# A twelve-stage decoder kernel: weights loaded a stage ahead, keys and values computed at other places, and three parts written as engine loops

**Trace summary.** How to read it: one execution, slowest core, us unless ns; L and a number is a source line. 1 busy time by engine, 2 the same in 40 slices (tenths; PEclk the granted TensorE clock), 3 DMA queues, 4 the chain that set the end, 5 groups by cost and what they waited for, 6 DMA issues and landing times. The chain is left out here.

```text
span 2864.6 us, 47826 instructions
## 1 busy us (share of the span) xinstructions
PE 2414.8 (84%) x18018; PEld 1803.7 (63%) x18020; DVE 1421.5 (50%) x2892; ACT 1151.9 (40%) x2783; POOL 692.3 (24%) x774
## 2 busy tenths in 40 slices
PE   5969729999696969899999799996879998998953
PEld 4857616667474967756665488884555567867832
DVE  3757511113464867631112366665665727327457
ACT  3548502224575625322222333334635534123234
POOL 3646340004354421040002122122101013103114
PEclk9989759999898989899999899997999999998976
DMA  4000241114000000242113400002000022102000
GB/s 148 2 23 2 108 179 49 44 41 180 16 2 6 1 19 2 93 173 81 45 45 127 150 1 1 1 1 89 1 1 1 1 89 76 43 1 67 23 32 30
DMA packets 60862, 142.90 MB, mean 50 GB/s; under 512 B 9998, under 2 KB 42638, under 8 KB 55441
## 3 DMA queue, kind: packets, MB, share of 16 engines
q1 hardware_dynamic: 54494, 123.05, 12.4%
q0 software_dynamic: 6144, 16.79, 1.8%
HBM read 97.21 MB, written 42.60 MB: 49 GB/s over the span
## 5 line engine op out<-in xcount | busy, mean ns | idle before, releaser
L3518 POOL TENSOR_TENSOR l3x_Pn<-l3x_Pn,l3x_fac 128x616 f32<-128x616 f32 (+2 forms) x96 | 70.4, 763 | 294.9 <-DVE l3x_fac L3556 294.9
L1479 DVE TENSOR_TENSOR l1f_work<-l1f_work,l1f_psU 128x512 f32<-128x512 f32 x55 | 37.8, 687 | 188.3 <-PE l1f_psU L1250 188.3
L1940 POOL TENSOR_TENSOR l2a_Pn<-l2a_Pn,l2a_rden 128x1024 f32<-128x1024 f32 x32 | 60.1, 1900 | 277.6 <-DVE l2a_rden L2181 277.6
L1479 DVE TENSOR_TENSOR l0f_work<-l0f_work,l0f_psU 128x512 f32<-128x512 f32 x39 | 26.8, 688 | 183.6 <-PE l0f_psU L1250 183.6
L1347 ACT ACTIVATE l1f_work<-l1f_psG 128x512 f32<-128x512 f32 x55 | 32.8, 597 | 192.3 <-PE l1f_psG L1243 192.3
L1266 PE MATMUL l1f_psY<-l1f_W,l1f_hT 128*128 (+1 forms) x440 | 104.2, 380 | 0.8 <-ACT l1f_hT L1353 0.8
L780 ACT ACTIVATE l1a_att_Pn<-l1a_att_psS,l1a_att_nmx 128x128 f32<-128x128 f32 x256 | 92.0, 421 | 1.7 <-DVE l1a_att_nmx L870 1.7
L780 ACT ACTIVATE l0x_Pn<-l0x_psS,l0x_nmx 128x128 f32<-128x128 f32 x256 | 92.0, 421 | 0.9 <-DVE l0x_nmx L870 0.9
L1266 PEld LDWEIGHTS l1f_psY<-l1f_W,l1f_hT 128*128 128x128 f32 x440 | 80.5, 190 | 16.7 <-issue 8.2
L614 POOL TENSOR_TENSOR l1a_att_Pn<-l1a_att_Pn,l1a_att_rden 128x512 f32<-128x512 f32 x64 | 66.6, 1041 | 72.1 <-DVE l1a_att_rden L877 72.1
L1184 POOL DMA_INDIRECT l1f_X<-results_by_expert,l1f_row x16 | 15.5, 970 | 281.1 <-DMA results_by_expert<-l1f_Y 276.5
(11 more groups left out here) (770 smaller groups left out, 7135.9 us busy)
## 6 DMA issues: line engine op xcount, KB each, us to landing
l1f_W<-in_l1f_w SPq DMA_DIRECT2D x9, 1536.0 KB, 22.1
l0f_W<-in_l0f_w SPq DMA_DIRECT2D x8, 1536.0 KB, 17.6
keys<-l0f_W SPq DMA_DIRECT2D x4, 2048.0 KB, 7.2
l3x_K<-keys SPq DMA_DIRECT2D x16, 512.0 KB, 5.6
values<-l1f_W SPq DMA_DIRECT2D x15, 512.0 KB, 3.1
rows_by_expert<-zeros SPq DMA_DIRECT2D x1, 4992.0 KB, 24.4
l0f_X<-rows_by_expert SPq DMA_DIRECT2D x39, 128.0 KB, 2.1
results_by_expert<-l0f_Y SPq DMA_DIRECT2D x39, 128.0 KB, 1.7
```

The costliest lines, as they stand in the source:

```text
L1479: nc.vector.tensor_tensor(h[n % 2], sg[n % 2], psU[:, :], ALU.mult).then_inc(h_ready, 1)
L1940: nc.gpsimd.tensor_tensor(part, part, rden[b % 2][:, 8 * u:8 * u + 8].unsqueeze(2).to_broadcast([P, 8, P]), ALU.mult)\
L3518: nc.gpsimd.tensor_tensor(v, v, fac[n % 3][:, s * HH:(s + 1) * HH].unsqueeze(2).to_broadcast([P, HH, SEG[s]]), ALU.mult)\
```

**Starting point.**

- profiled execution: 2866.34 us, its span 2864.6 us
- instructions: 47826
- TensorE, VectorE, ScalarE, GpSimd busy: 2414.8, 1421.5, 1151.9, 692.3 us
- TensorE's granted clock, mean: 0.923 of full speed
- TensorE busy in 375 to 400 us (rows are scattered): 0.00 of 25 us
- the last 24 of the 96 key units: 693.8 to 709.6 us
- TensorE busy in 1600 to 1625 us (end of the second experts): 11.13 of 25 us
- TensorE busy in 2800 to 2825 us (last stage): 4.04 of 25 us

**Reference program.**

```python
# layer 1, attention: norms, attention and scan
h = rmsnorm(x, norm1_w)                      # x * rsqrt(mean(x * x) + EPS) * w
x = x + attention(h @ qkv_w.T) @ o_w.T       # causal, 16 heads of 16
h2 = rmsnorm(x, norm2_w)
x = x + selective_scan(h2, in_w, out_w, A_log, Bp_w, Cp_w, dt_w, dt_b, gate_w)

# layers 0 and 1, feed-forward: 8 experts, the best 2 per token (layer 1 has a shared expert too)
g = silu(einsum('th,ehi->tei', xf, gate_w))
u = einsum('th,ehi->tei', xf, up_w)
combined = einsum('tei,eih,te->th', g * u, down_w, w)
out = shared + combined

# layer 3, cross attention: keys and values of three segments (77, 16 and 35 tokens) of the context
k, v = ctx_t @ Wk, ctx_t @ Wv                # and Wk_ip, Wv_ip on ctx_i, Wk_ap, Wv_ap on ctx_a

# layer 3, feed-forward: quantised to 8 bits with the extremes of the whole tensor
def _affine_quantize(x):
    amin, amax = (jnp.min(x), jnp.max(x))
    scale = jnp.maximum((amax - amin) / 255.0, 1e-08)
    zp = jnp.clip(jnp.round(-amin / scale) + QMIN, QMIN, QMAX)
    return jnp.clip(jnp.round(x / scale) + zp, QMIN, QMAX), scale, zp
def _sym_quantize(w):
    scale = jnp.maximum(jnp.max(jnp.abs(w)) / 127.0, 1e-08)
    return jnp.clip(jnp.round(w / scale), -127.0, 127.0), scale
def _qlinear(x, W, b):
    xq, sx, zx = _affine_quantize(x)
    wq, sw = _sym_quantize(W)
    return einsum('bsh,oh->bso', xq - zx, wq) * (sx * sw) + b
out = _qlinear(gelu(_qlinear(layernorm(x), W1, b1)), W2, b2)

x = x + attention_or_ffn(layernorm(x), ...)  # each of the twelve sublayers
```

**Patch.** The weights of both attentions of layer 0, of the scan and of the cross attention of layer 1 are loaded during the stage before theirs; the block-diagonal constants of the scan are laid out ahead instead of being built on the chip. The layer norm in place and the rms norms, once regions of their own, are parts of the causal attention and of the scan. In the first experts' stage 72 of the 96 key units are computed right after the routing, in a loop of three turns on TensorE and ScalarE, and stored in halves; the value tiles of the third segment follow the last 24 keys there, and the second experts' stage keeps the values of the other two segments. The shared tiles of layer 1 run as a loop of five turns of two tiles, and read their rows through a ScalarE copy. The value tiles are a loop on ScalarE. The constants of the kernel attention are computed in the stage before it, the weights of the last feed-forward are quantised on GpSimd in the last cross attention. In the last stage the largest and smallest element over the partitions are found with two small transposes and a VectorE reduction instead of a reduction on GpSimd, and scaling, clipping and rounding are shared out anew.

```diff
+class Loads(Region):
+
+
+    def __init__(self, nc, G, tag, parts):
+        super().__init__(nc, tag)
+        self.loaded, self.t, self.loads = self.sem("loaded"), {}, []
+        for name, shape, dt, src in parts:
+            self.t[name] = self.sb(name, shape, dt)
+            self.loads.append((self.t[name][:, :], src, self.loaded))
+        G.held.append(self)
+
+    def count(self):
+        return 16 * len(self.loads)
+
+
+def attention_loads(nc, G, A, tag):
+
+    parts = [(n, [P, DC * D], F32, A[f"{tag}_{n}"]) for n in ("Wq", "Wk", "Wv", "Wo")]
+    if tag == "l0a":
+        parts += [("bo", [P, D], F32, A["l0a_bo"])]
+    if tag == "l0x":
+        parts += [("bq", [P, DC], F32, A["l0x_bq"]), ("bk", [P, DC], F32, A["l0x_bk"]), ("bv", [P, D], F32, A["l0x_bv"]),
+                  ("bo", [P, D], F32, A["l0x_bo"]), ("m8", [P, NB * P // 4], U32, A["mask_bc"])]
+    if tag == "l1a":
+        parts += [("norm", [P, DC], F32, A["l1a_norm"])]
+    if tag == "l1x":
+        parts += [("m8", [P, NB * P // 4], U32, A["maskT"]), ("nbias", [P, 1], F32, A["nbias_bc"])]
+    return Loads(nc, G, tag + "_w", parts)
+
+
+def load_early(nc, G, tag, L):
+
+    G.ready[tag] = L
+    G.ahead = G.ahead + L.loads
+
+
+def close_stage(G, R):
+
+    if G.ready:
+        R.close()
+    else:
+        held, G.held = G.held[::-1], []
+        R.close(*held)
+
...
+        for dst, src, sem in G.ahead:
+            sp.dma_start(dst, src).then_inc(sem, 16)
+        sp.dma_start(G.ctxT[:, :], A["ctxT"]).then_inc(G.context_loaded, 16)
         sp.wait_ge(s_zero, 1)
         sp.dma_start(G.XS.rearrange("(t p) d -> p t d", p=P), G.zeros[:, :].unsqueeze(1).to_broadcast([P, NT, D])).then_inc(G.xs_zeroed, 16)
-        sp.wait_ge(s_ctx, 16)
+        if not G.ahead:
+            sp.wait_ge(G.context_loaded, 16)
...
+    early = tag in G.ready
+    L = G.ready.pop(tag) if early else attention_loads(nc, G, A, tag)
+    wq, wk, wv, wo = (L.t[n] for n in ("Wq", "Wk", "Wv", "Wo"))
+    loads, loaded, NL = ([] if early else L.loads) + G.ahead, L.loaded, L.count()
+    if G.next == "l0x":
+        load_early(nc, G, "l0x", attention_loads(nc, G, A, "l0x"))
+        loads = loads + G.ahead
+    G.ahead = []
     R = Region(nc, tag)
...
+        def save(g):
+            xg = slice(g * GB * D, (g + 1) * GB * D)
+            nc.scalar.activation(saved[:, xg], G.x[:, xg], ACT.Copy).then_inc(saved_ready, 1)
+
+        nc.scalar.activation(std[:, :], variances(G), ACT.Sqrt, bias=G.neg1e5[:, 0:1]).then_inc(std_ready, 1)
+        if normed == "rms":
+            save(0)
+            act.wait_ge(ms_ready, 1)
+            nc.scalar.activation(rt[:, :], ms[:, :], ACT.Sqrt, bias=eps[:, 0:1]).then_inc(root_ready, 1)
+            save(1)
         act.wait_ge(loaded, NL)
...
+        def normalise_layer(b):
+            dve.wait_ge(saved_ready, b // GB + 1)
+            xb = G.x[:, b * D:(b + 1) * D]
+            nc.vector.tensor_scalar(xb, xb, G.mv[:, b * 2:b * 2 + 1], rstd[:, b:b + 1], ALU.subtract, ALU.mult).then_inc(layer_ready, 1)
+
...
+            for b in range(3):
+                normalise_layer(b)
+            dve.wait_ge(root_ready, 1)
+            step.do(nc.vector.reciprocal(G.rrms[:, :], rt[:, :]))
+        normalise(0)
+        normalise(1)
...
+            if normed == "rms" and 3 <= i + 4 < NB:
+                normalise_layer(i + 4)
...
+        ck = W[:, GB * IN3:2 * GB * IN3] if keys else xn
+        wv = {g: W[:, 2 * GB * IN3:2 * GB * IN3 + DC * IN3] if keys else xT[:, g * DC * IN3:(g + 1) * DC * IN3] for g in values}
+        Vs = [W[:, (3 * keys * GB + i) * IN3:(3 * keys * GB + i + 1) * IN3] for i in range(2)]
+        value_tiles = [t for t in VALUE_TILES if t[0] in values]
...
+        def store_keys(n):
+            sp.wait_ge(kk_taken, FREE + (n + 1) * HU)
+            half = G.KD[n // 2].rearrange("p (b h m) -> p b h m", b=GB, h=2)[:, :, n % 2, :]
+            sp.dma_start(half, halves[n % 2].rearrange("p (b m) -> p b m", b=GB)).then_inc(kk_stored[n % 2], 16)
...
+            for n in range(2 * EARLY):
+                store_keys(n)
         sp.wait_ge(scattered, 16 * 2 * NB)
+        if keys:
+            sp.wait_ge(kk_stored[0], 16 + 16 * EARLY)
...
+        def early_keys(g):
+            for u, (s, j) in enumerate(by_half):
+                pe.wait_ge(kk_taken, g * (2 * HU) + (u + 1))
+                for c in range(DC):
+                    ins = nc.tensor.matmul((psG, psU, psH, psY)[u % FREE][:, 0:GB * SEG[s]], wk[s][:, c * IN3 + j * P:c * IN3 + (j + 1) * P],
+                                           G.ctxT[:, bass.ds(g * GT + c * NB * P, GT)].rearrange("p (b k) -> p b k", b=GB)[:, :, SEG0[s]:SEG0[s] + SEG[s]],
+                                           start=(c == 0), stop=(c == DC - 1))
+                ins.then_inc(kk_done, 1)
+
+        count()
+        if keys:
+            pe.wait_ge(kw_loaded, 16 * 3)
+            with pe.Fori(0, EARLY) as g:
+                early_keys(g)
+            pe.wait_ge(kk_taken, FREE + 2 * HU * EARLY)
+        if shared:
+            for n in range(LOOP[0]):
+                gate(n)
+                if n >= 1:
+                    transpose_h(n - 1)
+                up(n)
+                if n >= 1:
+                    down(n - 1)
+            with pe.Fori(0, (LOOP[1] - LOOP[0]) // 2) as t:
+                for i in range(2):
+                    n = t * 2 + (LOOP[0] + i)
+                    gate(n, LOOP[0] + i)
+                    transpose_h(n - 1, LOOP[0] + i - 1)
+                    up(n, LOOP[0] + i)
+                    down(n - 1, LOOP[0] + i - 1)
+        for n in range(LOOP[1] if shared else 0, NALL + 1):
             if n == max(NS - 2, 0):
...
+        def copy_rows(n, first=None):
+            first = n if first is None else first
+            if first >= 2:
+                act.wait_ge(u_done, n - 1)
+            else:
+                act.wait_ge(xT_ready, NB)
+            nc.scalar.activation(XT[first % 2][:, :], xT[:, bass.ds(n * D, D)], ACT.Copy).then_inc(XT_ready, 1)
...
+            with act.Fori(0, EARLY) as g:
+                for u, (s, j) in enumerate(by_half):
+                    if u % HU == 0:
+                        act.wait_ge(kk_stored[u // HU], g * 16 + 16)
+                    act.wait_ge(kk_done, g * (2 * HU) + (u + 1))
+                    nc.scalar.activation(halves[u // HU].rearrange("p (b j k) -> p j b k", b=GB, k=P)[:, j % (IN3 // P // 2), :, SEG0[s]:SEG0[s] + SEG[s]],
+                                         (psG, psU, psH, psY)[u % FREE][:, 0:GB * SEG[s]].rearrange("p (b k) -> p b k", b=GB), ACT.Copy)\
+                        .then_inc(kk_taken, 1)
...
+            with act.Fori(0, (LOOP[1] - LOOP[0]) // 2) as t:
+                for i in range(2):
+                    silu(t * 2 + (LOOP[0] + i), LOOP[0] + i)
+                    take_hT(t * 2 + (LOOP[0] + i - 1), LOOP[0] + i - 1)
+                    copy_rows(t * 2 + (LOOP[0] + i + 2), LOOP[0] + i + 2)
...
+            def take_values(n, m, i, round_):
+                act.wait_ge(vv_stored[i], round_ * 16 + 16)
                 for q in range(2):
-                    act.wait_ge(vv_done, 2 * n + q + 1)
-                    nc.scalar.activation(Vs[n % 2][0:m, q * 512:(q + 1) * 512], (psG, psU, psH, psX[0])[2 * (n % 2) + q][0:m, :], ACT.Copy)\
-                        .then_inc(vv_taken, 1)
+                    act.wait_ge(vv_done, n * 2 + (q + 1))
+                    nc.scalar.activation(Vs[i][0:m, q * 512:(q + 1) * 512], value_banks[2 * i + q][0:m, :], ACT.Copy).then_inc(vv_taken, 1)
+
+            with act.Fori(0, VL // 2) as t:
+                for i in range(2):
+                    take_values(t * 2 + i, P, i, t)
+            for n, (s, r0, m) in enumerate(value_tiles):
...
+            with dve.Fori(0, (LOOP[1] - LOOP[0]) // 2) as t:
+                for i in range(2):
+                    product(t * 2 + (LOOP[0] + i), LOOP[0] + i)
+                    take_y(t * 2 + (LOOP[0] + i - 1), LOOP[0] + i - 1)
...
+def scan_loads(nc, G, A):
+
+    parts = [(n, [P, size], F32, A["l1s_" + n]) for n, size in (("in", DC * SC), ("gate", DC * SC), ("dtw", P), ("dtb", 1), ("out", D), ("Alog", ST),
+                                                             ("norm", DC), ("B", ST * P), ("C", ST * P))]
+    return "scan", Loads(nc, G, "scan_w", parts)
...
+def kernel_attention_constants(nc, G, dve, step):
+
+    R = G.l3a
+    w, bias3, part, partb, b3, diag = R.w, R.bias3, R.part, R.partb, R.b3, R.diag
+    dve.wait_ge(R.loaded, 16 * len(R.loads))
+    for c in range(DC):
+        for k in range(5):
+            wd = w[:, c * 5 * D + k * D + c * P:c * 5 * D + k * D + (c + 1) * P]
+            step.sig(nc.vector.tensor_tensor(wd, wd, G.ident[:, :], ALU.add))
...
+def quantised_weights(nc, G, A):
+
+    R = Region(nc, "l3f_w")
+    R.w1q, R.wext, R.wtop, R.sw, R.isw = R.sb("w1q", [P, 2048], BF16), R.sb("wext", [P, 2]), R.sb("wtop", [P, 2]), R.sb("sw", [P, 2]), R.sb("isw", [P, 2])
```

(102 more changed lines are left out.)

772 lines of the change are left out of this document (372 added, 400 removed).

**Estimate beforehand.** TensorE, busy 84% of the span, was taken as the bound, so only its idle stretches could pay; 14 + 12 + 29 + 8 + 16 + 18 + 37 = 134 us, less about 8, gave 126: 2744 us, range 2712 to 2782.

**Effect.** Change in run time: -3.4%.

The changed kernel takes 2770.49 us (median of 4 runs, 2764.22 to 2792.49), the kernel before, in runs of its own beside it, 2871.44 us. The ratio of the mean times is 0.9657, with a 95% interval of 0.961 to 0.9705: about 101 us less, where 126 were forecast.

A forecast was written before the change was run, and what follows sets the result against it.

The forecast's parts named there:

- Stage starts: Weights issued earlier, norms merged: first attention 14 us, layer-1 norms 12, cross attentions and scan 9, 8 and 12.
- First experts: 72 of 96 key units fill TensorE's 49.86 us scatter wait; the combination limits the gain to about 20 less 4 us.
- Second experts: 5 of 17 value tiles leave this stage; the combination again limits the gain: about 18 us.
- Loops: Loop ends on engines that had none before: about 8 us lost, taken off the 134 us sum.
- Constants of the kernel attention: Kernel attention loses its constants, computed earlier: about 8 us gained.
- Last stage: Loses both weight range searches, late token ranges and the GpSimd reduction: 37 us gained in all.
- first product: Last stage: the first product comes about 9 us earlier.
- the end of the range searches: Last stage: hidden values' ranges bound by VectorE, 16 reductions of 2.27 us, instead of by stalls; no separate gain stated.
- the scale: Last stage, at the scale: 7 us gained.
- the tail: Last stage, in its tail: some 6 us gained.

The follow-up runs named there:

- second profile: The changed kernel run again without an edit, beside the follow-up runs: 2773.95 us (ratio 0.9671), profile span 2770.9 us at a mean clock of 0.935.
- first profile: The changed kernel in its original measurement, profiled in the longest of four runs: 2792.49 us, mean clock 0.929; the median was 2770.49 us.

**Why the prediction was right in direction and 25 us too large in the gain.**

**What happened.** The kernel went from 2871.44 to 2770.49 us (ratio 0.9657, 0.961 to 0.9705); 2744 us were forecast, with 2712 to 2782 as the range. The main cause of the gain is that TensorE's idle stretches at the starts of stages, during the scatter of the first experts and in the last stage were filled or removed: TensorE stood idle for 449.8 us of the span before and for 346.2 in the second profile of the changed kernel (span 2770.9 us), while its busy time rose by 9.9 us. Put back one at a time: the weights loaded at each stage's own start cost 25.7 us (2799.65 against 2773.95 us), the experts of before made their two stages 16.3 and 12.2 us longer (2794.56 us in all), and the last two stages of before cost 16.1 us (2790.09 us), the last stage being 27.8 us longer and the cross attention ahead of it 9.9 us shorter.

**Stage starts: right in sum.** Forecast were 14 us at the first attention, 12 at the norms of layer 1, and 9, 8 and 12 for the two cross attentions and the scan, 55 in all. The stages lost 16.1, 11.7, 8.8, 10.2 and 8.8, 55.6 in all. The scan was 3 us short: with its loads at its own start it took 136.6 us against 128.5, so the early load gives it 8.1 us. The early load explains little of the cross attentions (2.8 and 2.5 us): with the loads at their own start the first transpose still came 4.3 and 5.0 us earlier in them than before, by the masks and norms moved from ahead of it.

**First experts: right, for the reason given.** 16 us were forecast and 15.2 came. The step was that only the part of the keys that reached beyond the combination can be gained. Before, the keys ended at 710.0 us, the combination at 695.1 and the stage, with the last store landed, at 717.5, so 22.4 us lay behind the combination. In the second profile it ends at 675.8 and the stage at 677.4: 1.6 us. The difference of 20.8 is the gain, less 5.6 by which the combination comes later in the stage (4.6 in the first profile, where the stage gained 16.2); 20 less 4 were forecast. Moving some 47 us of keys forward gave a third of that.

**Second experts: the term was too large.** 18 us were forecast, 12.3 came. Before, the combination ended at 1597.1 us, the values at 1605.8 and the stage at 1609.4, so only 12.3 us lay behind the combination, and more than that only an earlier combination could give. The forecast named this limit and did not read its size from the trace. Now the stage ends 1.2 us behind the combination, which comes 1.1 us earlier in it.

**Loops: wrong, to the other side.** 8 us were set aside for the ends of loops on engines that had none. The shared tiles follow each other at 5.60 us in both forms, and from the first to the last gate activation of the second experts are 309.6 us before and 309.7 after. The loops over keys (15.7 us for 24 units in both forms) and values (1.72 us from copy to copy, 1.71 before) are no slower. The turns cost nothing.

**Constants of the kernel attention: wrong.** The step was that computing them a stage earlier hides 8 us. The attention did lose 8.4 us, but the stage ahead grew by 8.0. VectorE computes them for 9.3 us between two adds that free TensorE's banks, and TensorE waits 5.94 us for the next one. Moved back, the two stages took 187.5 and 154.7 us instead of 195.3 and 146.7, and the kernel 2770.31 us: no difference. "Earlier" is hidden only where the engine that does the work is not itself being waited for.

**Last stage: right in kind, too large by 7.** 37 us were forecast, 28.7 and 29.8 came in the two profiles. Step by step in the first of them: first product 7.1 us earlier in the stage (9 forecast), the end of the range searches another 11.9 (15 were left for them in the sum), the scale another 8.7 (7), the tail 1 (6). The searches run without a gap now, as forecast: 16 of them in 35.2 us, against 46.3 before. The tail is the largest miss, and nothing had been worked out for it: the rounding of a group on GpSimd takes 1.72 us in the new sharing (1.60 before), and TensorE still waits 1.4 to 1.6 us for it several times.

**The last cross attention: the step that was missing.** Nothing was set down for the stage in which the last stage's weights are now loaded and quantised, and it grew by 17.1 us: 11.9 in its second loop over scores, 3.4 in its first, 1.8 behind them. Some 10 of the 11.9 are the load: the two matrices of 1 MB are issued 0.5 us ahead of the next batch's keys, inside the second loop over scores. TensorE waits 6.93 us for the keys, runs the next 10 us at a mean clock of 0.62, and the loop takes 118.5 us instead of 106.6. With the same load issued one batch earlier, while TensorE projects and needs no keys, both the wait and the low clock behind it are gone and the loop takes 108.0 us; the kernel took 2768.05 us against 2773.95, which the intervals of the two do not separate. The 1.8 us behind the loops (62.3 us before, 64.1 after) go away with the old last two stages (62.5). The first loop differs between runs in which its code is the same (102.9 to 122.7 us over seven profiles, 103.4 before), and the runs show no effect of the change on it: with the old code of the last two stages it took 109.9 us. In the longest the waits inside the loop were 1.1 to 2.6 us and the clock 0.78, in the shortest 0.4 to 1.1 us and 0.92. Each fall of the clock in the longest came behind such a pause; what lengthened the pauses is open. The Trainium skill ("TensorE: Matmul & The Clock Gate", Loop structure matters more than you think) warns that a long DMA wait between matmuls leaves them to run cold. The trace of the second loop agrees (0.62 behind the wait of 6.93 us), and a pause of 2.49 us for GpSimd is followed by the lower clock too (0.57).

**The account.** By the second profile 93.7 us came of 126, some 32 short: 17.1 in the last cross attention, 7.6 at the constants, 7.2 in the last stage, 5.7 in the second experts, 2.6 in the attention of layer 2 (whose code is unchanged, and which took 340.9 to 343.1 us over the runs) and 0.8 in the first experts, together 41.0, less 8 for the loops and 0.6 at the stage starts. By the medians 101 us came, since the profiled run of before (2866.34 us) lies 5 us below its median and the profiled run of the changed kernel (2772.65 us) 2 us above the median of 2770.49.

**What to carry to other kernels.**

Before work or a load is moved into an earlier stage, look at what that stage waits for at that very place: 8 us of constants were only carried from one stage to the next because VectorE was the engine being waited for, and 2 MB issued ahead of a loop's own operands cost 10 us of that loop that the same 2 MB did not cost one batch earlier. Where two chains end a stage, the gain from shortening the longer one is no more than its lead over the other, and that lead can be read from two rows. A total that agrees with a theory proves little when another stage drifts by 6 us from run to run; compare the stages that the edit touches.

**What was not expected of the hardware.**

- Loops over two tiles per turn on TensorE, ScalarE and VectorE cost nothing measurable: 5.67 and 5.53 us in turn, against 5.60 written out. The same holds for the loops over keys and values.
- The granted clock of one and the same loop of small matmuls lay between 0.78 and 0.94 in eight profiles, and it took 87 to 106 us. Two profiles of the very same kernel differ by 15.9 us in this loop (122.7 and 106.8 us up to the first product behind it), so one profile can mislead by that much.
- Inside this loop pauses of TensorE of 1.07 to 2.62 us were followed by stretches at 1.2 GHz (granted clock 0.50), while one of 1.79 us was not.
- With the largest and smallest value over the partitions found through two small transposes and a VectorE reduction, 2.5 us pass from the end of the last range search to the first scaling. With the reduction on GpSimd, which came 8.6 us after the search, it was 11.1 us. Of the 8.7 us between the two some 1.3 are small VectorE steps that now run behind the start of the scaling (4 ahead of it instead of 11).
